# Turning quantised activations in pairs as 32-bit elements, with weight rows to match, and a new order of work at the head and the seam

## The edit

A quantised tile is kept as fp16 with the 1536 still in it. Two neighbouring fp16 columns are read as one 32-bit element and turned by four f32 transposes against an f32 identity (`ident_w`) instead of eight 16-bit ones. After a turn partition r holds columns 2r and 2r+1 of a block of 256 side by side; ScalarE's copy out of PSUM splits them into two 128-column blocks and adds -1536. The rows of `w1` and `w2` are loaded in the matching order, each piece taking every second row of 256. VectorE's second rounding pass and the buffers `q16` are gone. In the head TensorE and VectorE do the second filter pair later and the tables earlier, and the scaling of `Wg[2]` goes from ScalarE to GpSimd. In each convolution step the statistics `ln1`/`ln2`, the norms and the weight pieces have new places. At the seam the last two `ln2` with their norms and stores come later, and the sign and rounding pieces are spread between the parts of tile 0.

```diff
-    xq1 = A("xq1", [128, D], BF16)
+    xq1 = A("xq1", [128, D], F16)
...
-    q16 = [A(f"q16{i}", [128, D], F16) for i in range(2)]
-    xq2o = [A(f"xq2o{i}", [128, D], BF16) for i in range(4)]
+    xq2o = [A(f"xq2o{i}", [128, D], F16) for i in range(4)]
...
+    def row_pairs(n):
+        first = (n // 2) * 256 + n % 2
+        return slice(first, first + 255, 2)
...
-            return (w1_t[dc * 128:(dc + 1) * 128, c * 1024:(c + 1) * 1024],
+            return (w1_t[row_pairs(dc), c * 1024:(c + 1) * 1024],
...
-        return (w2_t[n * 128:(n + 1) * 128, :],
+        return (w2_t[row_pairs(n), :],
...
     def turn_half(t, c):
-        return psT[3][:, D * (turns.index((t, c)) % 2):D * (turns.index((t, c)) % 2) + D]
+        return split(psQ[3][:, D * (turns.index((t, c)) % 2):D * (turns.index((t, c)) % 2) + D])
+    def split(pairs):
+        return pairs.rearrange("p (b r s) -> p b s r", b=4, s=2)
+    def blocks(tile):
+        return tile.rearrange("p (b s r) -> p b s r", b=4, s=2)
...
+        def turn_pairs(half_ps, src, done):
+            for c in range(4):
+                mm = e.transpose(half_ps[:, c * 128:(c + 1) * 128],
+                                 src.bitcast(F32)[:, c * 128:(c + 1) * 128], ident_w[:])
+            mm.then_inc(done, 1)
...
-            turn(turn_half(t, c), xq2o[c], xq2_turn)
+            turn_pairs(half(3, turns.index((t, c)) % 2), xq2o[c], xq2_turn)
...
# VectorE: rounding
-        def round_to(dst, src, m_col, ready, k, qs, ds):
-            q = q16[n16[0] % 2]
-            n16[0] += 1
-            e.tensor_scalar(q[:], src, m_col, 1536.0, OP.mult, OP.add)._wait_ge(
-                ready, k).then_inc(qs[0], 1)
-            e.tensor_scalar(dst[:], q[:], -1536.0, None, OP.add)._wait_ge(*qs).then_inc(ds, 1)
+        def round_to(dst, src, m_col, ready, k, done):
+            e.tensor_scalar(dst[:], src, m_col, 1536.0, OP.mult, OP.add)._wait_ge(
+                ready, k).then_inc(done, 1)
...
# VectorE: head
-        filters(1)
         take_xnT(1)
-        normalise(2)
         scale_wv()
+        tables()
+        normalise(2)
+        filters(1)
+        row(0)
         take_xnT(2)
         normalise(3)
-        row(0)
+        wide_ident()
         eval_v(0)
-        tables()
...
# ScalarE: the copy of a turned tile
-            e.activation(xq2T[c][:], turn_half(t, c), ACT.Identity)._wait_ge(
+            e.activation(blocks(xq2T[c][:]), turn_half(t, c), ACT.Identity, bias=nmagic16)._wait_ge(
...
# ScalarE: a convolution step
-        scale_w(2)
         for i in range(3, NALL):
             first, end = jobs_of(i)
+            a, b, c = (min(first + m, end) for m in (2, 5, 6))
             copy_re1(i)
-            if i >= 5:
-                ln2(i - 3)
+            work(first, a)
+            if LEAD <= i + 2 < NALL:
+                ln1(i + 2)
             if i == 17:
                 quant1(0)
-            mid = (first + end) // 2
-            work(first, mid)
+            work(a, b)
             copy_re2(i - 1)
...
-            if LEAD <= i + 2 < NALL:
-                ln1(i + 2)
-            work(mid, end)
+            work(b, c)
+            if i >= 5:
+                ln2(i - 3)
+            work(c, end)
...
# ScalarE: the seam
-        ln2(16)
-        quant1(1)
-        w2_sign(6)
-        w2_sign(7)
         relu(0, 0)
         square(0, 0)
-        w2_sign(8)
+        w2_sign(6)
+        quant1(1)
         power(0, 0)
+        w2_sign(7)
         relu(0, 1)
...
-        ln2(17)
         relu(0, 3)
...
         w2_sign(15)
+        ln2(16)
         for t in range(1, NT):
...
             power(t, 1)
+            if t == 1:
+                ln2(17)
...
# GpSimd
+        for c in range(8):
+            w = Wg[2][:, c * D:(c + 1) * D]
+            e.tensor_scalar(w, w, gamma_s[:, c:c + 1], None, OP.mult)._wait_ge(
+                beta_mm, c + 17).then_inc(wg_set[2], 1)
...
             work(first, mid)
+            if LEAD <= i + 2 < NALL:
+                normalise1(i + 2)
+            work(mid, end)
+            xadd(i)
             if i >= 5:
                 normalise2(i - 3)
-            work(mid, end)
-            xadd(i)
-            if LEAD <= i + 2 < NALL:
-                normalise1(i + 2)
```

More of the change, by code:

```diff
@@ L99, in build_nc @@
     ident = A("ident", [128, 128], BF16)
+    ident_w = A("ident_w", [128, 128], F32)
     hm_s = A("hm_s", [128, NHALO], F32)
@@ L201, in build_nc @@
     psT = [p.bitcast(BF16) for p in ps]
+    psQ = [p.bitcast(F16) for p in ps]
     def sem(name):
@@ L219, in build_nc @@
     MAGIC = 12582912.0
-    eps5, eps8, nmagic = (cc[:, i:i + 1] for i in range(3))
+    eps5, eps8, nmagic, nmagic16 = (cc[:, i:i + 1] for i in range(4))
     wf = {n: trig[:, i * 128:(i + 1) * 128]
@@ L247, in build_nc @@
         "xn_turn", "y2_turn", "xq1_turn", "xq2_turn"))
+    ident_set = sem("ident_set")
     cc_set, row_set, trig_set, k_set, v_raw, v_set = (sem(n) for n in (
@@ L255, in build_nc @@
     tot_set, scale_set, chain_set = (sem(n) for n in ("tot_set", "scale_set", "chain_set"))
[L256 to L259, removed]
+    t1_set, am1_set, m1_set, xq1_set = (sem(n) for n in (
+        "t1_set", "am1_set", "m1_set", "xq1_set"))
+    t2_set, am2_set, acc_set, m2_set, xq2_set = (sem(n) for n in (
+        "t2_set", "am2_set", "acc_set", "m2_set", "xq2_set"))
     add_set, bn_set, mv_set = (sem(n) for n in ("add_set", "bn_set", "mv_set"))
@@ L303, in has_v @@
         return LEAD - 1 <= i and i + 1 < NALL
-    ring = [("filt", 0), ("filt", 1), ("t1", 0), ("filt", 2), ("filt", 3), ("t1", 1), ("row", 0),
+    ring = [("filt", 0), ("filt", 1), ("t1", 0), ("t1", 1), ("row", 0), ("filt", 2), ("filt", 3),
             ("v", 0), ("t1", 2), ("v", 1), ("t1", 3), ("row", 3), ("v", 2), ("t1", 4), ("v", 3),
@@ L462, in turn_xq1 @@
             if t < 2:
-                half_ps = psT[pair("t3", t)][:, 0:D]
+                half_ps = half(pair("t3", t), 0)
             else:
-                half_ps = turn_half(t, None)
+                half_ps = half(3, turns.index((t, None)) % 2)
                 turn_free(t, None)
+            if t == 0:
+                e.wait_ge(ident_set, 1)
             e.wait_ge(xq1_set, t + 1)
-            turn(half_ps, xq1, xq1_turn)
+            turn_pairs(half_ps, xq1, xq1_turn)
         def turn_xq2(t, c):
@@ L583, in tensor_program @@
         turn_xn(0)
-        filters(1)
         turn_xn(1)
         row_beta(0)
+        filters(1)
         proj_v(0)
+        row_bias(0)
         turn_xn(2)
-        row_bias(0)
         proj_v(1)
@@ L669, in vector_program @@
     def vector_program(e):
-        for i, val in enumerate((1e-5, 1e-8, -MAGIC)):
+        for i, val in enumerate((1e-5, 1e-8, -MAGIC, -1536.0)):
             e.memset(cc[:, i:i + 1], val).then_inc(cc_set, 1)
@@ L687, in scale_wv, with wide_ident @@
                     beta_mm, c + 1).then_inc(wg_set[0], 1)
+        def wide_ident():
+            e.tensor_scalar(ident_w[:], ident[:], 1.0, None, OP.mult)._wait_ge(ident_in, 16).then_inc(
+                ident_set, 1)
         def tables():
@@ L807, in mean_b @@
                             OP.mult).then_inc(scale_set, 1)
-        n16 = [0]
         chain_n = [0]
-        def round_to(dst, src, m_col, ready, k, qs, ds):
-            q = q16[n16[0] % 2]
-            n16[0] += 1
-            e.tensor_scalar(q[:], src, m_col, 1536.0, OP.mult, OP.add)._wait_ge(
-                ready, k).then_inc(qs[0], 1)
-            e.tensor_scalar(dst[:], q[:], -1536.0, None, OP.add)._wait_ge(*qs).then_inc(ds, 1)
+        def round_to(dst, src, m_col, ready, k, done):
+            e.tensor_scalar(dst[:], src, m_col, 1536.0, OP.mult, OP.add)._wait_ge(
+                ready, k).then_inc(done, 1)
         def scale_chain(t, pre, amax, w, rs_set, m_set):
@@ L842, in quant1 @@
                 e.wait_ge(xq1_turn, t)
-            round_to(xq1, t1[:], col(ch, 8, 2 * t, 4), chain_set, chain_n[0],
-                     (q1_set, t + 1), xq1_set)
+            round_to(xq1, t1[:], col(ch, 8, 2 * t, 4), chain_set, chain_n[0], xq1_set)
         def eval_up(t, c):
@@ L871, in round2 @@
                 e.wait_ge(xq2_turn, u - 3)
-            round_to(xq2o[c], t2f[c][:], col(ch, 8, 2 * t + 1, 4), chain_set, m_ready[0],
-                     (q2_set, u + 1), xq2_set)
+            round_to(xq2o[c], t2f[c][:], col(ch, 8, 2 * t + 1, 4), chain_set, m_ready[0], xq2_set)
         def add_stats(t):
@@ L898, in vector_program @@
         beta_cols()
+        take_xnT(1)
+        scale_wv()
+        tables()
+        normalise(2)
         filters(1)
-        take_xnT(1)
-        normalise(2)
-        scale_wv()
+        row(0)
         take_xnT(2)
         normalise(3)
-        row(0)
+        wide_ident()
         eval_v(0)
-        tables()
         take_xnT(3)
@@ L1011, in take_xnT, with scale_w1 @@
                 xn_turn, j + 1).then_inc(xnT_set, 1)
-        def scale_w(g):
+        def scale_w1():
             for c in range(8):
-                w = Wg[g][:, c * D:(c + 1) * D]
```

(58 more changed lines are left out.)

## The program it belongs to

```python
def attn(x):                       # x: [4, 4096, 1024] f32
    xn = layernorm(x)*gamma + beta
    v, x1, x2 = split(xn @ W_in + b_in, 3)
    y = causal_conv(v, k0) * x1    # 128 taps per channel
    y = causal_conv(y, k1) * x2
    return x + y @ W_out + b_out

def bitlinear(x, norm_w, w):
    xh = rmsnorm(x) * norm_w
    s = 127 / max(abs(xh), axis=-1)
    xq = round(xh*s) / s                      # 8-bit activations
    wq = clip(round(w/mean|w|), -1, 1)*mean|w|  # ternary weights
    return xq @ wq.T

def ffn(x):
    h = bitlinear(x, norm1_w, w1)             # 1024 -> 4096
    h = act_scale*relu(h)**2 + act_bias
    return bitlinear(h, norm2_w, w2)          # 4096 -> 1024

x = layernorm(x + attn(x))
x = layernorm(x + ffn(x))
```

## The kernel as it stood

| | before |
|---|---|
| median of 3 runs | 940.25 us |
| profiled execution: time / span of its slowest core | 938.19 / 936.6 us |
| cores, span | 924.3 to 936.6 us |
| granted TensorE clock, by core | 0.971 to 0.980 |
| PE / PEld busy | 855.0 / 407.3 us |
| DVE / ACT / POOL busy | 693.6 / 641.6 / 262.4 us |
| share of the chain that ended last: PE, ACT, issue, DVE, DMA, POOL | 45, 20, 11, 9, 9, 4% |

### Its profile

One profiled execution on the slowest core, in us unless ns is written; L12 is line 12 of the kernel. 1 busy time (PEld: TensorE's weight loads), 2 busy tenths in 40 slices (PEclk: granted clock), 3 DMA queues, 4 the chain that ended last, 5 costly groups with the idle time before them and its releaser, 6 DMA issues.

```text
span 936.6 us, 13091 instructions; the slowest of 8 cores (924.3 to 936.6 us)
## 1 busy us (share of the span) xinstructions
PE 855.0 (91%) x4468; PEld 407.3 (43%) x4504; DVE 693.6 (74%) x922; ACT 641.6 (68%) x988; POOL 262.4 (28%) x212
## 2 busy tenths in 40 slices
PE   4779899999998988886599999999999999999996
PEld 1333344444444433333244444444444444444443
DVE  2666899888997768975568777777878777777863
ACT  4525878888886757639757666866677666866673
POOL 6030012243666666615311111211111211211110
PEclk9899999999999989988799999999999999999999
DMA  9993879978877666745201000000001010100001
GB/s 192 217 202 52 248 225 283 280 232 255 257 228 190 211 201 220 232 172 170 81 1 35 13 34 23 35 35 12 34 25 35 12 35 23 35 35 12 23 23 46
DMA packets 36881, 109.38 MB, mean 117 GB/s; under 512 B 4928, under 2 KB 7120, under 8 KB 36432
## 3 DMA queue, kind: packets, MB, share of 16 engines
q1 hardware_dynamic: 31104, 99.83, 34.6%
q0 software_dynamic: 4848, 8.67, 5.9%
q10 hardware_dynamic: 864, 0.04, 0.1%
HBM read 102.51 MB, written 14.69 MB: 125 GB/s over the span
## 4 chain that ended last, share of the span: by engine, by line
PE 45%; ACT 20%; issue 11%; DVE 9%; DMA 9%; POOL 4%; SPq 0%; ACTq 0%; POOLq 0%; DVEq 0%
PE ps L576 14%; PE ps L554 12%; PE ps L430 7%; ACT sqj L1108 4%; ACT xq2T L1048 3%; DMA stg<-w_t 3%; PE ps L529 3%; PE ps L437 3%; PE ps L518 2%; DMA Wg<-W_in 2%; DMA sc_w<-kept 2%; PE ps L497 2%; PE ps L496 2%; ACT r1s L1103 2%; ACT xpsq L1080 1%
## 5 line engine op out<-in xcount | busy, mean ns | idle before, releaser
L554 PE MATMUL ps<-wq,xq1T 128*128 128x512 fp8e4 x1024 | 232.2, 383 | 0.0
L1275 POOL TENSOR_SCALAR t2f<-r1s,asab 128x1024 f32<-128x1024 f32 x64 | 79.4, 1241 | 376.8 <-ACT r1s L1103 376.8
L554 PEld LDWEIGHTS ps<-wq,xq1T 128*128 128x128 bf16 x1024 | 100.2, 99 | 118.8 <-issue 4.1
L850 DVE TENSOR_TENSOR t2f<-t2f,nw2r 128x1024 f32<-128x1024 f32 x64 | 79.8, 1247 | 91.5 <-ACT sqj L1108 91.5
L430 PE MATMUL ps<-Wg,xnT 128*128 128x512 bf16 x601 | 140.1, 383 | 2.7 <-ACT xnT L1010 1.5
L1097 ACT ACTIVATE r1s<-ps,ch 128x1024 f32<-128x1024 f32 x64 | 71.2, 1113 | 88.2 <-PE ps L554 88.2
L576 PE MATMUL ps<-wq2a,xq2T 128*128 128x512 fp8e4 x512 | 115.7, 379 | 0.6 <-ACT xq2T L1048 0.6
L576 PE MATMUL ps<-wq2b,xq2T 128*128 128x512 fp8e4 x512 | 113.1, 380 | 0.0
L430 PEld LDWEIGHTS ps<-Wg,xnT 128*128 128x128 bf16 x624 | 60.8, 99 | 74.3 <-issue 5.5
L852 DVE TENSOR_REDUCE am<-t2f 128x1 f32<-128x1024 f32 x64 | 78.1, 1220 | 2.2
L576 PEld LDWEIGHTS ps<-wq2b,xq2T 128*128 128x128 bf16 x512 | 49.5, 98 | 56.9
(11 more groups left out here) (137 smaller groups left out, 1314.0 us busy)
## 6 DMA issues: line engine op xcount, KB each, us to landing
stg<-w_t SPq DMA_DIRECT2D x128, 512.0 KB, 6.7
out<-outb SPq DMA_DIRECT2D x16, 512.0 KB, 2.6
xr<-x_own SPq DMA_DIRECT2D x15, 512.0 KB, 9.3
Wg<-W_in POOLq DMA_DIRECT2D x24, 256.0 KB, 28.1
sc_xp<-xpo SPq DMA_DIRECT2D x16, 256.0 KB, 8.3
xp<-sc_xp SPq DMA_DIRECT2D x16, 256.0 KB, 2.7
Wo<-W_out POOLq DMA_DIRECT2D x8, 256.0 KB, 26.6
sc_w<-kept SPq DMA_DIRECT2D x16, 128.0 KB, 3.6
```

The source lines that it names most:

```text
L554: mm = e.matmul(half(i, h), xq1T[t % 2][:, dc * 128:(dc + 1) * 128], wq1[:, o:o + 512], start=(dc == 0), stop=(dc == 7))
L850: e.tensor_tensor(t2f[c][:], t2f[c][:], nw2r[:, c * 1024:(c + 1) * 1024], OP.mult)._wait_ge(sq2_set, u + 1).then_inc(t2_set, 1)
L1275: e.tensor_scalar(t2f[c][:], r1s[c % 2][:], asab[:, 0:1], asab[:, 1:2], OP.mult, OP.add)._wait_ge(relu2_set, u + 1).then_inc(h_set, 1)
```

## Timing with the edit

Change in run time: +2.6%.

The changed kernel took 966.78 us (median of four runs, 957.35 to 980.47) beside 940.12 us before, a ratio of 1.0255 with a 95% interval of 1.018 to 1.033: slower by about 24 us. Part of that number is a lower granted clock: in the profiled execution all eight cores were granted 0.81 from about 34 to 194 us, while in the execution of 957.35 us the mean clock of every core was 0.960 to 0.969 (0.937 to 0.944 in the profiled one), so that about 17 us are there in any case.

The account below looks back on a forecast made before the run. TensorE was taken to set the feed-forward stage's pace, busy 99.43 of 100 us. From 940, 17 for the turns and 9 for the seam gave 914; with 2 allowed for new waits, 916 us, 80% range 903 to 937.

Parts of the forecast that it names:

- 17 us gained by the turns: Feed-forward stage, TensorE: four 32-bit turns replace eight at the same 0.056 us pitch, saving 1.1 us a step, 17 over 15.
- 9 by the seam: Seam before the feed-forward stage: moving the norm statistics back returns about 9 us of TensorE's 16.6 us of waits.
- 0 to 1 by head and convolution steps: Head and convolution stage: the change only swaps orders of work that is nearly full already, gaining 0 to 1 us.
- this very case: Turns: a 190 ns 32-bit weight load sets the pitch at about twice 0.056 us; turns gain nothing, time near 931 us.
- The strongest way to slower: Turns: each costs 0.21 us like the f32 matmul, 30 us more against 9 gained, about 961 us; slower overall given 0.18.
- 16.6 us of waits named: Seam: TensorE waits 10.5 us for the first quantised hidden tile and 6.1 us for a relu; about 9 should return.
- the removed VectorE passes buy next to nothing by themselves: Feed-forward stage: removing five 0.43 us VectorE rounding passes per tile buys nothing by itself, since TensorE sets the pace.

## Review

### Why the prediction was wrong

The forecast was 916 us, from 17 us gained by the turns, 9 by the seam, and 0 to 1 by head and convolution steps. The kernel took 966.78 us, a ratio of 1.0255.

**The main cause, and the step that failed: "head and convolution stage only swap orders of work that is nearly full already: 0 to 1 us".** With the order of ScalarE's and GpSimd's work inside the convolution steps put back alone, everything else as changed, the kernel took 931.64 us, a ratio to the kernel before of 0.9876 (0.9844 to 0.9909). The order thus costs 35 us by the medians and 28 between the lowest times; by the median core of a die, in executions in which no core's mean clock was under 0.96, it is 947 to 948 us against 922 to 925, some 24 us. The step looked at how full the engines were, and not at who waits for what they deliver. The second norm of tile i-3 frees the buffer into which tile i+3 of x is loaded. The change made it GpSimd's last work of a step, while the sync queue kept the load of x in the middle of its list, with four weight-piece loads behind it. A queue that waits in order holds back those as well: at the load of x it waited eight times, 61.7 us in all, for the norm (190 to 440 us), and the pieces then arrived late for GpSimd's rounding, ScalarE's signs, the copy of `Pb` behind them in ScalarE's list, and at last TensorE. Before the change the queue had waited for that norm twice, 22.5 us in all. With nothing altered but the place of that load and the two transfers beside it, behind all eight piece loads, a kernel that had taken a ratio of 1.0147 came to 0.9955, 18 us, while the engines kept the changed order, and TensorE's waits from 255 to 430 us, on one core, fell from 30.8 to 17.0 us. Taking the copy of `Pb` forward by one piece left it at 1.011: the wait for `Pb` fell, another rose, and all of TensorE's waits there stayed at 29.1 us. With `Wg[2]` scaled by ScalarE in each case, the median core of the second die took 939.0 us with the changed order, 924.3 with the transfers moved and 916.5 with the old order, so that the queue's share is about 15 of 22 us. The other 7 to 8 are not accounted for by it; which of the other swaps holds them stays open.

**The scaling of `Wg[2]` on GpSimd was not priced at all.** GpSimd took 2.83 us for each of the eight pieces where ScalarE took 1.13, and TensorE waited 6.4 us for them. With it back on ScalarE the ratio went from 1.0255 to 1.0147 (1.0062 to 1.0232); the intervals overlap, so that these 10 us are no firm size. With the steps' order put back as well, the same edit took the time from between 929.2 and 931.6 us to 924.8 and 927.0, about 4 us. The cost was thus some 4 to 10 us, and the forecast had no term for it.

**The turns: the term of 17 us was mis-sized.** It supposed that a 32-bit turn keeps the 16-bit turn's pitch of 0.056 us. Measured is 0.109 us, and half as many turns then win nothing. With the turns alone on the kernel before it took 937.27 us, a ratio of 0.9971 (0.994 to 1.0002), about 3 us. The forecast named this very case (the 32-bit weight load doubles the pitch, about 931 us) and still put the 17 us into its sum; the rows at hand, the f32 filters with a weight load of 190 ns against 98 and a quarter of the 16-bit rate per column, were the only evidence on 32-bit operands and pointed that way. The strongest way to slower that it named, 0.21 us a turn, did not happen. That the kernel with the steps' order put back took 931.64 us is in part luck: it holds a gain of about 3 us by the turns and a loss by `Wg[2]` that the forecast did not have. The Trainium skill's TensorE: Matmul & The Clock Gate (Weight-path perf modes) says that the fast weight load has no win for fp32. The traces agree as far as the load goes: 141 ns in the turns against 98 for 16 bits. The Trainium skill's TensorE: Matmul & The Clock Gate (Terms) says that the transpose mode is 4 times faster for FP32, without saying than what; here a turned column cost 0.109 / 128 = 0.85 ns against 1.67 ns in the f32 filters, twice and not four times faster.

**The seam's 9 us were about right, though not all as reckoned.** Of the 16.6 us of waits named, the 6.1 us for the relu are gone and the 10.5 for the first quantised tile became 7.1: 9.5 us less. With the scaling and the steps' order both put back, so that turns, head and seam were changed, the two executions at a clock not lowered took 924.8 and 927.0 us, against a mean of 937.5 for the turns alone: about 11 us for head and seam together, where 9 to 10 were forecast; how they divide was not tried. From the last residual to the first closing sum of the second stage it takes 38.6 us in place of 46.5, but that is a rough measure: with the turns alone the last residual comes later and the stretch is 2 us shorter without any change at the seam, and in the changed kernel the first step behind it grew by 3.4 us. In the changed kernel the convolution stage had used all this up before: its last residual came 29 us later.

**That the removed VectorE passes buy next to nothing by themselves** was right too: VectorE is 34 us less busy, the regular steps of the second stage are 0.17 us shorter, and from its first to its last closing sum the kernel with the turns alone takes 432.9 us in place of 433.7.

**The lower clock** of the profiled execution (0.81 from 34 to 194 us) adds to the measured time but is not the cause: the changed kernel took 957.35 us even where the mean clock of every core was 0.960 or more. Three of its four executions had cores at 0.93 to 0.94 in the mean, of the kernel before 6 of 26 had cores at 0.955 or less; whether the change makes the lower clock more frequent stays open.

### What to carry to other kernels

When an engine's list is put in a new order, follow every buffer that the moved work frees to the queue that refills it, and read what stands behind that transfer in the queue: a wait in the middle of an in-order queue is paid by all that follows it. Moving such a transfer, and the two beside it, behind the other loads of the step won 18 us here with nothing else altered. A narrower count of instructions is a gain only when the cost of the wider one is known: the pitch of consecutive operations in a trace tells it, busy time and instruction counts do not. And a wait that shrinks is not yet a gain: taking one copy forward halved TensorE's wait for it and left the sum of its waits, and the time, about as they were.

### What the runs showed of the hardware

- f32 turns of 128 columns followed each other every 0.109 us at full clock, 16-bit ones every 0.056; their weight loads took 141 and 98 ns.
- A copy of ScalarE out of PSUM of 1024 fp16 elements, split into two interleaved halves, took 1101 ns; the plain bf16 one had taken 1009 ns.
- Scaling a 128x1024 bf16 tile by a column took 2.83 us on GpSimd and 1.13 us on ScalarE.
- The granted clock also stood at a value between its two levels (1.2 and 2.4 GHz, 0.5 and 1.0): 0.81 on all cores from 34 to 194 us in the changed kernel's profiled execution, with 16 matmuls of 512 columns in 4.38 us against 3.62. The Trainium skill's TensorE: Matmul & The Clock Gate (Seeing it yourself) describes a peak-current limit that takes a whole die to 13/16 of the clock. The value agrees. The extent does not: with `Wg[2]` back on ScalarE only two cores of one die had it in the profiled execution. In 20 of 26 executions of the kernel before, no core's mean clock was under 0.96. What sets it off was not settled.
